# Cross-attention scores made once as plain fp32 in two row groups, probabilities turned by transposes

### Which function is being tuned?

```python
q_hk = (hidden_q @ Wq.T).reshape(b, s, H, K)              # H = 16 heads
q_big = jnp.einsum('bshk,hkq->bshq', q_hk, w_kc_q)
kv_rope = kv_c * cos[None] + _rotate_half(kv_c) * sin[None]  # (2, 512, 64)
q_r = jnp.einsum('bshq,hqr->bhsr', q_big, W_qr)
k_r = jnp.einsum('bld,hdr->bhlr', kv_rope, W_kr)
scores = jnp.einsum('bhsr,bhlr->bhsl', q_r, k_r)          # (2, 16, 256, 512)
attn = jax.nn.softmax(scores, axis=-1)
ctx_c = jnp.einsum('bhsl,bld->bhsd', attn, kv_rope)
ctx_lat = jnp.einsum('bhsd,hkd->bshk', ctx_c, w_kc_kv)
out = ctx_lat.reshape(b, s, H * K) @ Wo.T
```

### What does the change do?

The scores are made once, with the queries on the partitions, as plain fp32 (contraction 64): the two heads of the pair stand in two row groups of the array (`tile_position`), and each writes a bank of its own. VectorE takes the maxima of both heads in one instruction of 1024 columns. ScalarE takes the exponentials with the negated maximum as bias and gets the row sums with them (`accum_out`). GpSimd multiplies each 128x512 tile by the reciprocal of its sums. TensorE turns the tiles with sixteen 128x128 transposes per unit; ScalarE copies those of one head out, VectorE those of the other. `xpv` runs two rounds after the scores, and ScalarE copies its result out. The split of queries and keys, the second making of the scores, the transposes of the maxima, the sums on GpSimd and TensorE and the reciprocal of 256 columns are gone. VectorE's `xmax` of the second query tile stands behind its `xrecip` of the first.

The diff, cut to its core (declarations, the early stage's copies of the keys, and the placement of the expert stage's first steps are left out):

```diff
-        QA = sb("QA", [P, NQ, 2, SEQ], F32R, scope=late)
...
+        Qx = sb("Qx", [P, NQ, SEQ], scope=late)
+        Pq = sb("Pq", [P, 2, 2, 2, LK], scope=late)
+        xmneg = sb("xmneg", [P, 2, 2, 2], scope=late)
+        xsums = sb("xsums", [P, 2, 2, 2], scope=late)
+        xrcp = sb("xrcp", [P, 2, 2, 2], scope=late)
         sil = sb("sil", [P, 3, SEQ], scope=late)
...
-            def blank_maxima(n):
...
+            pool.wait_ge(exp_ps, 2 * NGRP)
...
-            for n in range(NUNIT + LAG - 1):
...
+            def normalised(n, qt):
+                pool.wait_ge(xrcp_sb, 2 * n + qt + 1)
+                for hh in range(2):
+                    g.tensor_scalar(Pq[:, n % 2, qt, hh, :], Pq[:, n % 2, qt, hh, :], xrcp[:, n % 2, qt, hh:hh + 1], None,
+                                    ALU.mult).then_inc(xnorm_sb, 1)
+            for n in range(NUNIT):
                 if n in (3, 4):
                     reciprocal_root(0, n - 1)
-                if n == NPAIR + LAG + 3:
+                if n == NPAIR + 3:
                     reciprocal_root(1, 0)
-                if n == NPAIR + LAG + 4:
+                normalised(n, 0)
+                if n == NPAIR + 4:
                     reciprocal_root(1, 1)
+                normalised(n, 1)
             reciprocal_root(1, 2)
...
                 if n >= 2:
-                    pe.wait_ge(qlo_sb, 2 * n)
-                if n >= 3:
-                    pe.wait_ge(xm_sb, 2 * (n - 2))
+                    pe.wait_ge(xq_sb, n)
+                if n >= 5:
+                    pe.wait_ge(ctxn_sb, n - 4)
...
-            def xmax(n, r):
+            def xscores(n, qt):
+                b, s = n // NPAIR, n % NQ
+                if qt == 0:
+                    pe.wait_ge(xq_sb, n + 1)
+                if n == 0 and qt == 0:
+                    pe.wait_ge(max_sb, 2 * NGRP)
+                    pe.wait_ge(kvT_sb, 2)
+                if n == 0 and qt == 1:
+                    pe.wait_ge(exp_sb, 2 * NGRP)
+                if n >= 1:
+                    pe.wait_ge(xexp_sb, 4 * (n - 1) + 2 * qt + 2)
+                for hh in range(2):
+                    rows = slice(DC * hh, DC * hh + DC)
+                    mm = pe.matmul(bank(2 * qt + hh), Qx[rows, s, qt * P:(qt + 1) * P], kvT[rows, b * LK:(b + 1) * LK],
+                                   start=True, stop=True, tile_position=(DC * hh, 0))
+                mm.then_inc(xs_ps, 1)
+            def probs_T(n, qt, hh):
+                if n == 0 and qt == 0:
+                    if hh == 0:
+                        pe.wait_ge(rcp_sb, NGRP)
+                    else:
+                        pe.wait_ge(U_out, NPAIR)
+                else:
+                    pe.wait_ge((xT_act, xT_dve)[hh], 2 * n + qt)
+                pe.wait_ge(xnorm_sb, 4 * n + 2 * qt + hh + 1)
+                for kc in range(NKC):
+                    mm = pe.transpose(ps[:, 4 + hh, kc * P:(kc + 1) * P], Pq[:, n % 2, qt, hh, kc * P:(kc + 1) * P], ident)
+                mm.then_inc(xT_ps, 1)
+            def xpv(n):
                 b = n // NPAIR
-                hh, qt = r // 2, r % 2
...
-            def xmaxT(n):
...
+                pe.wait_ge(xT_act, 2 * n + 2)
+                pe.wait_ge(xT_dve, 2 * n + 2)
+                pe.wait_ge(xq_sb, min(NUNIT, n + 5))
                 if n >= 1:
-                    pe.wait_ge(xm_sb, 2 * n)
...
-            def xexp(n, kc):
...
-            def xsum(n):
...
-            def xpv(n, kc):
...
+                    pe.wait_ge(ctxn_sb, n)
+                for kc in range(NKC):
+                    for hh in range(2):
+                        mm = pe.matmul(ps[DC * hh:DC * hh + DC, 6, 0:SEQ], kv_dup[:, NKC * b + kc, 0, :],
+                                       probs[:, n % 2, kc, hh * SEQ:(hh + 1) * SEQ], start=(kc == 0), stop=(kc == NKC - 1))
+                mm.then_inc(xpv_done, 1)
...
             query(0)
             query(1)
-            for n in range(NUNIT + LAG + 1):
+            for n in range(NUNIT + 2):
                 for r in range(4):
-
                     if n == 0 and r == 0:
                         attn_pv(NGRP - 1)
-                    if n == 0 and r == 2:
+                    if n == 0 and r == 1:
                         attn_sum(NGRP - 1)
-                    if n < NUNIT:
-                        xmax(n, r)
-                    if LAG <= n < NUNIT + LAG:
-                        xexp(n - LAG, r)
+                    if n < NUNIT and r % 2 == 0:
+                        xscores(n, r // 2)
+                    if n == NUNIT and r % 2 == 0:
+                        for p in range(3 * (r // 2), 3 * (r // 2) + 3):
+                            out_proj(2, p)
+                            out_proj(3, p)
+                    if 1 <= n <= NUNIT and r in (1, 3):
+                        for hh in range(2):
+                            probs_T(n - 1, r // 2, hh)
+                    if r == 1 and n + 2 < NUNIT:
+                        query(n + 2)
...
-                    if n == NUNIT:
...
+                if n >= 2:
+                    xpv(n - 2)
+                if n == NUNIT:
+                    for e in range(4):
+                        scaled_T(0, e)
             out_proj(2, 6)
             out_proj(3, 6)
+            for e in range(4, NE):
+                scaled_T(0, e)
             up(0)
...
-            def query_hi(n):
+            def query_out(n):
                 act.wait_ge(q_ps, n + 1)
-                for rows in range(2):
...
-            def xexp(n, kc):
...
+                a.activation(Qx[:, n % NQ, :], ps[:, query_bank(n), 0:SEQ], ACT.Copy).then_inc(xq_sb, 1)
+            def xexp(n, qt):
+                act.wait_ge(xmax_sb, 2 * n + qt + 1)
+                if n >= 2:
+                    act.wait_ge(xT_ps, 4 * (n - 2) + 2 * qt + 2)
+                for hh in range(2):
+                    a.activation(Pq[:, n % 2, qt, hh, :], ps[:, 2 * qt + hh, :], ACT.Exp, bias=xmneg[:, n % 2, qt, hh:hh + 1],
+                                 accum_out=xsums[:, n % 2, qt, hh:hh + 1]).then_inc(xexp_sb, 1)
+            def turned(n, qt):
+                act.wait_ge(xT_ps, 4 * n + 2 * qt + 1)
+                if n == 0:
                     act.wait_ge(pv_done, NGRP)
-                if kc == 0 and n >= 2:
+                if n >= 2:
                     act.wait_ge(xpv_done, n - 1)
-                    act.wait_ge(xadd_sb, 3 * n - 3)
-                a.activation(probs[:, n % 2, kc, :], ps[:, 2 + u % 2, :], ACT.Exp).then_inc(xexp_sb, 1)
+                a.activation(probs[:, n % 2, :, qt * P:(qt + 1) * P], ps[:, 4, :].rearrange("p (k q) -> p k q", k=NKC),
+                             ACT.Copy).then_inc(xT_act, 1)
+            def context_out(n):
+                b, p = n // NPAIR, n % NPAIR
+                act.wait_ge(xpv_done, n + 1)
+                a.activation(ctxn[:, p, b * SEQ:(b + 1) * SEQ], ps[:, 6, 0:SEQ], ACT.Copy).then_inc(ctxn_sb, 1)
...
-            def maxima_rows(n):
...
+            query_out(0)
+            query_out(1)
+            for n in range(NUNIT + 1):
+                if n == 0:
+                    attn_ct(NGRP - 1)
+                if n >= 3:
+                    context_out(n - 3)
                 for r in range(4):
-                    if LAG <= n < NUNIT + LAG:
-                        xexp(n - LAG, r)
-                    if n == 0 and r == 1:
-                        attn_ct(NGRP - 1)
+                    if 1 <= n <= NUNIT and r in (0, 2):
+                        turned(n - 1, r // 2)
+                    if n < NUNIT and r in (0, 2):
+                        xexp(n, r // 2)
+                    if r == 1 and n + 2 < NUNIT:
+                        query_out(n + 2)
...
-            def query_lo(n):
...
-            def xmax(n, r):
...
+            def xmax(n, qt):
+                dve.wait_ge(xs_ps, 2 * n + qt + 1)
+                v.tensor_reduce(xmneg[:, n % 2, qt, :], ps[:, 2 * qt:2 * qt + 2, :], AX.X, ALU.max,
                                 negate=True).then_inc(xmax_sb, 1)
-            def xmax_split(n):
...
-            def xrecip(n):
...
+            def turned(n, qt):
+                dve.wait_ge(xT_ps, 4 * n + 2 * qt + 2)
+                if n == 0:
+                    dve.wait_ge(pv_done, NGRP)
                 if n >= 2:
-                    dve.wait_ge(ctxn_sb, n - 1)
...
-            def xnorm(n):
...
+                    dve.wait_ge(xpv_done, n - 1)
+                v.tensor_copy(probs[:, n % 2, :, SEQ + qt * P:SEQ + (qt + 1) * P],
+                              ps[:, 5, :].rearrange("p (k q) -> p k q", k=NKC)).then_inc(xT_dve, 1)
+            def xrecip(n, qt):
+                dve.wait_ge(xexp_sb, 4 * n + 2 * qt + 2)
+                v.reciprocal(xrcp[:, n % 2, qt, :], xsums[:, n % 2, qt, :]).then_inc(xrcp_sb, 1)
...
-            query_lo(0)
-            query_lo(1)
-            for n in range(NUNIT + LAG + 2):
-                if n == NPAIR + LAG + 3:
+            for n in range(NUNIT + 1):
+                if n == NPAIR + 3:
```

(201 more changed lines are left out.)

100 lines of the change are left out of this document (5 added, 95 removed).

### What does the profiler show before the change?

One profiled execution on the slowest core, in us unless ns is written; L12 is line 12 of the kernel. 1 busy time (PEld: TensorE's weight loads), 2 busy tenths in 40 slices (PEclk: granted clock), 3 DMA queues, 4 the chain that ended last, 5 costly groups with the idle time before them and its releaser, 6 DMA issues.

```text
span 279.5 us, 4563 instructions
## 1 busy us (share of the span) xinstructions
PE 252.7 (90%) x1682; PEld 173.7 (62%) x1682; DVE 188.7 (67%) x338; ACT 132.9 (48%) x276; POOL 104.7 (37%) x132
## 2 busy tenths in 40 slices
PE   7999999999999699998889988899896999798691
PEld 3667666667655377665656656677663776476570
DVE  3394467556234958877777779773759599756884
ACT  1514566444235236666555565545334434346480
POOL 4569511112112406775354654446245353002022
PEclk9999999999856979999999999999998899999997
DMA  7999000000001740000000000000000000000011
GB/s 258 421 418 402 7 0 2 4 0 4 0 1 60 129 96 0 2 0 0 2 0 0 2 2 0 0 2 0 0 2 0 0 1 2 1 0 2 0 39 38
DMA packets 4341, 13.27 MB, mean 47 GB/s; under 512 B 480, under 2 KB 992, under 8 KB 4192
## 3 DMA queue, kind: packets, MB, share of 16 engines
q1 hardware_dynamic: 3888, 10.90, 10.0%
q0 software_dynamic: 288, 1.57, 3.0%
q10 hardware_dynamic: 144, 0.52, 0.5%
HBM read 14.04 MB, written 0.52 MB: 52 GB/s over the span
## 4 chain that ended last, share of the span: by engine, by line
PE 62%; DVE 25%; ACT 6%; issue 4%; POOL 1%; POOLq 0%; ACTq 0%
DVE xrcp L1207 8%; PE ps L741 6%; PE ps L476 6%; PE ps L669 5%; PE ps L689 4%; DVE xs L1250 4%; DVE xmneg L1189 3%; PE ps L756 3%; PE ps L690 3%; PE ps L585 3%; ACT QA L994 3%; PE ps L525 3%; PE ps L716 3%; PE ps L548 3%; PE ps L717 3%
## 5 line engine op out<-in xcount | busy, mean ns | idle before, releaser
L1004 ACT ACTIVATE probs<-ps 128x512 f32<-128x512 f32 x64 | 38.2, 598 | 55.7 <-PE ps L717 55.1
L1189 DVE TENSOR_REDUCE xmneg<-ps 128x1 f32<-128x512 f32 x64 | 42.9, 685 | 14.3 <-PE ps L690 14.0
L385 POOL TENSOR_TENSOR psums<-psums,probs 128x512 f32<-128x512 f32 x30 | 38.5, 1283 | 17.2 <-ACT probs L1004 15.0
L689 PE MATMUL ps<-KA,QA 128*128 128x512 f32 x64 | 30.6, 478 | 10.4 <-DVE xmneg L1189 10.3
L381 POOL TENSOR_TENSOR psums<-probs 128x512 f32<-128x512 f32 x15 | 19.2, 1279 | 46.9 <-ACT probs L1004 46.9
L741 PE MATMUL ps<-probs,kv_dup 128*64 128x256 f32 x256 | 32.8, 400 | 0.0
L994 ACT ACTIVATE QA<-ps 64x256 fp32r<-64x256 f32 x64 | 24.2, 378 | 14.5 <-PE ps L669 13.3
L1207 DVE RECIPROCAL xrcp<-ps 128x256 f32<-128x256 f32 x16 | 28.1, 1756 | 3.9 <-PE ps L728 3.6
L1182 DVE TENSOR_TENSOR QB<-ps,QA 64x256 fp32r<-64x256 f32 x32 | 13.4, 419 | 21.5 <-ACT QA L994 21.0
L938 ACT ACTIVATE probs<-ps 128x1024 f32<-128x1024 f32 x16 | 16.4, 1023 | 23.7 <-PE ps L491 23.7
L716 PE MATMUL ps<-QA,KA 128*128 128x512 f32 x64 | 26.6, 415 | 0.0
(11 more groups left out here) (137 smaller groups left out, 468.9 us busy)
## 6 DMA issues: line engine op xcount, KB each, us to landing
wu_sb<-in_wu SPq DMA_DIRECT2D x4, 640.0 KB, 11.1
wm_sb<-in_wm SPq DMA_DIRECT2D x4, 512.0 KB, 11.9
wb_sb<-in_wb SPq DMA_DIRECT2D x4, 384.0 KB, 10.0
wa_sb<-in_wa SPq DMA_DIRECT2D x4, 256.0 KB, 9.5
w13T<-in_w POOLq DMA_DIRECT2D x1, 1024.0 KB, 8.1
f_sb<-in_f ACTq DMA_DIRECT2D x1, 512.0 KB, 4.6
kvb_sb<-in_kvb SPq DMA_DIRECT2D x1, 512.0 KB, 7.5
x_nat<-in_x_rows SPq DMA_DIRECT2D x1, 512.0 KB, 15.4
```

The source lines that it names most:

```text
L385: g.tensor_tensor(psums[:, s, :], psums[:, s, :], probs[:, s, kc, :], ALU.add).then_inc(xadd_sb, 1)
L689: pe.matmul(o, QA[:, s, hh, q], KA[:, b * LK:(b + 1) * LK], start=True, stop=False)
L1004: a.activation(probs[:, n % 2, kc, :], ps[:, 2 + u % 2, :], ACT.Exp).then_inc(xexp_sb, 1)
L1189: v.tensor_reduce(xmneg[:, n % 4, qt, hh:hh + 1], ps[:, u % 2, :], AX.X, ALU.max, negate=True).then_inc(xmax_sb, 1)
```

### What were the times without the change?

| | |
|---|---|
| time, median of 3 runs | 280.37 us (280.11 to 281.51) |
| the profiled execution: its time, its span | 282.05 us, 279.5 us |
| mean granted TensorE clock | 0.957 |
| TensorE busy | 252.7 us (90% of the span) |
| VectorE, ScalarE, GpSimd busy | 188.7, 132.9, 104.7 us |
| first and last start of the matmul of L689 (`xmax`) | 89.7 us, 222.1 us |
| 96 to 216 us: TensorE, VectorE busy | 109.4 us, 89.1 us of 120 |
| last scaling of a unit's result (L1212) | starts at 249.25 us |

### What did the forecast say?

The prediction took TensorE to bound the cross-attention rounds (busy 109.4 of 120 us). Sixteen rounds falling from 8.3 to about 7.4 us save 14, the tail 9: 280.4 - 23 = 257 us, range 247 to 272.

### What happened to the run time?

The edit saved 7.6% of the run time.

The changed kernel takes 259.25 us (median of 4 runs, 259.06 to 260.38) against 280.56 us (280.11 to 281.51): a ratio of 0.9245 with a 95% interval of 0.9209 to 0.9281, 21.3 us faster. Further runs of the kernel before at a mean clock of 0.963 took 280.3 us, where the changed kernel at 0.965 took 259.36. The prediction was 257 us, 247 to 272.

A forecast was written before the change was run, and what follows sets the result against it.

The forecast's parts named there:

- TensorE is the bound before, with about 8 us of work a unit: Cross-attention rounds before the change: TensorE, busy 109.4 of 120 us, is the limit; a round lasts 8.3 us.
- the term for row sums and transposed maxima: TensorE's work per unit before the change: row sums and maxima add about 1 us.
- New list of 6.9 to 7.4 us a unit: TensorE's work per unit after the change: scores, sixteen transposes, query and context product take 6.9 to 7.4 us, against 8.
- The two row groups run together, so that the scores of both heads overlap: Score matmuls on TensorE: 0.16 us busy each instead of 0.24, so a unit pays 1.9 us for scores.
- Sixteen rounds of 8.3 us become 7.4, 14 us saved: Cross-attention rounds: each, with its extra work, should take about 7.4 us instead of 8.3; sixteen save 14 us.
- ScalarE and VectorE's loop of 6 us: Changed rounds: maxima (1.21), two exponentials (1.2), reciprocal and handovers (about 0.6), run twice a unit, take 6 us.
- GpSimd multiplies a tile in 1.28 us, the price of its addition: GpSimd's normalisation in the changed rounds: four tiles a unit take 5.1 us at 1.28 each.
- The forecast's rival, 2.3 us a tile: GpSimd's per-row multiplication takes about 2.3 us, four 9.2 a unit; rounds lose 14 us, about 287 us; chance of slower 0.09.
- Behind the rounds 9 us saved, most of it on the path: Tail until the last unit is scaled: 27 us becomes 16 to 18; 9 saved, mostly on the path.

### Why was the prediction right, and which of its steps were not?

The time came out 2 us above the forecast and inside its range. **The main cause of the 21 us:** TensorE no longer stands waiting in a loop through ScalarE and VectorE. Before, a round in the middle lasted 8.42 us although TensorE's own list of work for it was 7.36. With only VectorE's reciprocal cut from 256 columns (1.76 us) to 16 and TensorE's work unchanged, the kernel before took 266.8 us instead of 280.3: 13.5 us, and rounds of 7.36 us.

The rest, 7.5 us between 266.8 and 259.25, is not simply the shorter list. In the middle of the stage the changed kernel's round is 0.45 us shorter (6.91 against 7.36), but its first four rounds are 3.1 us longer (29.2 against 26.1), of which 2.2 went when GpSimd's tiles were cut to 64 columns. So from the first score matmul to the last the changed kernel takes 116.1 us and the kernel before with the short reciprocal 117.5, 1.4 more. From there to the last projection it is 22.5 against 26.9, 4.4 saved. Those make 5.8 us; the other 1.7 are not assigned, and no run takes the 4.4 apart.

- **"TensorE is the bound before, with about 8 us of work a unit": this step failed.** It took TensorE, busy 91% of the time, for what sets the round. The list is 7.36 us; the term for row sums and transposed maxima, put at 1 us, is 0.66, and the context product takes 1.78 and not 1.95 where the next instruction follows at once. The remaining microsecond of a round was the wait for VectorE's first maximum. The step did the sum no harm, and that was luck: the saving was counted from the measured round of 8.3 us and not from the list, so the wait was in it under another name. With 15 us of TensorE's matmuls left out, the kernel before gained only 8.8 us. The chain of waits had it in plain sight, one 1.77 us reciprocal every 8.43 us.
- **New list of 6.9 to 7.4 us a unit: right**, 6.91. Scores of both heads take 2.12 (1.9 forecast), the sixteen transposes 1.95 (2.1 forecast).
- **The two row groups run together, so that the scores of both heads overlap: right, and it decides the outcome.** With both heads in one row group the kernel took 283.45 us, 24 more, and would have been slower than before. The Trainium skill, TensorEngine Tiling (Array Packing), section Theoretical Speedup, gives up to 2x for a contraction of at most 64; here four fp32 instructions took 1.06 us in two groups and 1.91 in one, 1.8x.
- **Sixteen rounds of 8.3 us become 7.4, 14 us saved: right.** From the first score matmul to the last it is 132.4 us before and 116.1 after, 16.3 less, or 7.3 us a round. About 3.4 us of it, by estimate, is not the change's: the profile of before has TensorE's clock at 0.50 to 0.69 at 98 to 102 and at 214 to 218 us, that of after at 1.00. That leaves about 13. The average hides that a round in the middle fell by 1.51 us, while the first four together took 29.2 us instead of 27.8.
- **ScalarE and VectorE's loop of 6 us (maxima, exponentials, reciprocal, twice a unit) stays below the list: right.** It takes 5.9 us. Reading the sums out takes ScalarE another 0.2 us, so two exponentials take 1.45 instead of 1.2 us, the reciprocal 0.17, and the loop did not hold TensorE up in the middle of the stage.
- **GpSimd multiplies a tile in 1.28 us, the price of its addition: wrong, 1.57.** The four tiles fill 6.2 of 6.9 us. It costs nothing in the middle rounds: cut to 64 columns, the round stayed at 6.91 us. At the two ends, where TensorE waits for the tiles, it costs 3.7 us. The forecast's rival, 2.3 us a tile, did not occur; by its own terms, 280.4 and 14 more less 9, that case sums to 285 us and not to 287. The Trainium skill, GPSIMD Engine Reference, section 4.1 Engine selection, calls one-input elementwise work on GpSimd roughly line-rate; here a one-input tile took 1.57 us, more than a two-input addition of that size (1.28) and more than twice VectorE's copy of one (0.68), and the measurement decides.
- **Behind the rounds 9 us saved, most of it on the path: the size of the saving right, its share on the path too high.** From the last first-pass scores to the last unit's result it is 27.6 us before and 17.8 after, 9.8 saved. But the last projection then starts 4.05 us behind that result instead of 0.36, since the transposes for the experts (L726) and the shared expert's matmuls (L750), which used to fill the waits, now stand in front of it. 3.7 us went back that way, and 6.1 remained. Timelines of the two kernels, before first:

```profile
248.31 1.89 PE L808 MATMUL ps<-x2T,sh_sb 128*128 128x256 f32 x8
249.25 0.42 DVE L1212 TENSOR_TENSOR ctxn<-ps,xrcp 128x256 f32<-128x256 f32 x1
250.03 1.03 PE L756 MATMUL ps<-U_sb,ctxn 128*128 128x256 f32 x4
```

```profile
223.19 0.39 ACT L949 ACTIVATE ctxn<-ps 128x256 f32<-128x256 f32 x1 [1.15 <-PE ps L682]
224.06 0.61 PE L726 MATMUL ps<-identb,xs 128*128 128x128 bf16 x8
...
225.13 0.88 PE L726 MATMUL ps<-identb,xs 128*128 128x128 bf16 x8 [0.47 <-ACT xe L958]
225.85 1.95 PE L750 MATMUL ps<-x2T,sh_sb 128*128 128x256 f32 x8
...
227.63 1.03 PE L696 MATMUL ps<-U_sb,ctxn 128*128 128x256 f32 x4
```

The sum came out near because its largest term, the mean round before less the mean round after, held although its reason did not; what it had too high is the end of the stage, 9 us for 6.1. With the slow clock taken off, the two profiles differ by 19 us in this stage, and the timed medians by 21.3; the 2 us between are not taken apart.

### What carries over to other kernels?

An engine that is busy 90% of a stage need not be what sets it: follow the chain of waits through one round, and if it closes on itself through other engines, that loop is the limit and the engine's own list is the next one. In such rounds, cutting the engine's work pays only for the part that stands inside the loop (0.46 of 0.93 us a round here, 8.8 of 15 us in the whole kernel), while one long instruction on another engine can be worth more (13.5 us for a 1.76 us reciprocal that can be taken on two columns instead of 256). When work is moved to an idle engine, price it where the pipeline starts and drains as well as per round.

### What did the runs show of the hardware that was not expected?

- A reciprocal on VectorE takes 1.76 us for 256 fp32 columns, a multiplication of the same size 0.42.
- GpSimd's multiplication by a per-row factor takes 1.57 us for 512 fp32 columns and 0.43 for 64: about 2.5 ns a column and 0.27 us besides (worked out from the two). Its two-input addition of 512 columns takes 1.28.
- An exponential that also sums its row is two instructions on ScalarE, 0.68 and 0.20 us, overlapping; a pair with sums takes 1.45 us.
- An fp32 transpose of 128x128 is one instruction and takes 0.12 us in a row of eight, where an fp32 matmul is two instructions.
- In both kernels' profiles TensorE's granted clock fell at about 75 us and stood at 0.50 (1.2 GHz) until about 88 us, just ahead of the rounds; TensorE had been busy 39.4 of the 40 us from 40 to 80 us. The kernel before without the second matmul of each maximum also had TensorE busy 39.4 of those 40 us and kept a clock of 1.00 until 100 us, so the runs do not show what sets it. In the run with short tiles on GpSimd the clock stayed at 1.00, and the first scores started at 84.7 us instead of 89.7. The spread between runs of one kernel goes with the clock: the kernel before took 275.32 us at a mean of 0.986 and 300.61 at 0.890.
